# Unpacked twelve-word index rows for TensorE, and gathering ahead of adding in the relation stage of a four-layer graph network

## The diff under test

The four-word packed rows go. A row now has twelve words, one whole number in each: eight words for the six half-chunk values of a unit (source tiles or source places) and four for its three chunks (destination tiles or places). Four tables are made, one for each kind of stage, with the two parts of a row shifted against each other, so that one row holds what the gather of unit u+2 and the add of unit u need (u+2 and three back in the weighted sums). A unit costs one load of twelve registers where it cost one of four; each value is used as it was loaded. Each stage brings its table to SBUF itself. In the relation stage a step loads 24 words for the factors and four words twice for the adds, and TensorE's order becomes: spread the factors of step h+1, then add step h.

```diff
-def load_unit(s, pe, table, unit, slot):
-    pe.reg_load(s.unit_regs[slot * WORDS:(slot + 1) * WORDS], table[0:1, bass.ds(unit * WORDS, WORDS)])
-def unit_word(s, pe, slot, word):
-    return pe.snap(s.unit_regs[slot * WORDS + word], min_val=0, max_val=(1 << 30) - 1)
-def field(nc, value, n, bits, most):
-    if n:
-        value = value // (1 << n * bits)
-    return nc.s_assert_within(value % (1 << bits), 0, most, skip_runtime_bounds_check_because="the packed fields are tiles and places")
...
+def bring_table(sp, s, dram, done):
+    sp.dma_start(s.table[:, :], row_of(dram[0:P * UC * ROW])).then_inc(done, 16)
+def load_row(s, pe, row, rows=1):
+    pe.reg_load(s.unit_regs[0:rows * ROW], s.table[0:1, bass.ds(row * ROW, rows * ROW)])
+def tile_at(s, pe, n):
+    return pe.snap(s.unit_regs[n], min_val=0, max_val=TILES - 1)
+def place_at(s, pe, n):
+    return pe.snap(s.unit_regs[n], min_val=0, max_val=PLACE_MAX)
...
                 def gather(i, ahead, u):          # neighbour sums
-                    load_unit(s, pe, s.tabs[0], i * 6 + (ahead * 6 + u), u)
-                    tiles = src_tiles(nc, s, pe, u)
+                    load_row(s, pe, i * 6 + (ahead * 6 + u))
...
-                                             s.xp[:, bass.ds(tiles[c * Q + q], 1), :], start=q == 0, stop=q == Q - 1)
+                                             s.xp[:, bass.ds(tile_at(s, pe, c * Q + q), 1), :], start=q == 0, stop=q == Q - 1)
...
-                        place = places[c]
+                        place = place_at(s, pe, BLOCK_WORDS + c)
...
                 def spread_nodes(i, ahead, h):    # relation stage
-                    for n in range(2):
-                        load_unit(s, pe, s.tabs[0], unit + n, h * 2 + n)
+                    load_row(s, pe, unit, 2)
...
                 def add(i, h):
+                    for n in range(2):
+                        pe.reg_load(s.unit_regs[n * CHUNK_WORDS:(n + 1) * CHUNK_WORDS],
+                                    s.table[0:1, bass.ds((i * 6 + (h * 2 + n)) * ROW + BLOCK_WORDS, CHUNK_WORDS)])
...
                     for h in range(H):
-                        add(i, h)
                         if not (final and h == H - 1):
                             spread_nodes(i, (h + 1) // H, (h + 1) % H)
+                        add(i, h)
```

More of the change, by code:

```diff
@@ L48 @@
 ROWS = SLOTS * P
-WORDS = 4
-TILE_BITS = 5
-PLACE_BITS = 12
+BLOCK_WORDS, CHUNK_WORDS = 8, 4
+ROW = BLOCK_WORDS + CHUNK_WORDS
+AHEAD = 2
+BACK = 3
+SPARE = 8
 UC = -(-UNITS // P)
@@ L363, in count_phase @@
         bank_i = sb("bank_i", [P, UC * UN * Q], I32)
-        bank_f = sb("bank_f", [P, UC * UN * Q])
+        d_place = sb("d_place", [P, UC * UN * Q])
+        s_place = sb("s_place", [P, UC * UN * Q])
         s_f = sb("s_f", [P, UC * UN * Q])
[L366 to L369, removed]
+        scaled = sb("scaled", [P, UC * UN * Q])
+        none = sb("none", [1, SPARE * ROW], I32)
+        unit_s = sb("unit_s", [P, UC, BLOCK_WORDS], I32)
+        unit_p = sb("unit_p", [P, UC, BLOCK_WORDS], I32)
+        unit_d = sb("unit_d", [P, UC, CHUNK_WORDS], I32)
+        unit_o = sb("unit_o", [P, UC, CHUNK_WORDS], I32)
         d_lin = sb("d_lin", [P, UC * UN], I32)
@@ L380, in count_phase @@
         s_fill = sem("fill")
+        s_none = sem("none")
         blocks = lambda t: t[:, :].rearrange("p (c n) -> p c n", n=UN * Q)
@@ L391, in _ @@
                 sp.wait_ge(s_tabs, 1)
-                for n in range(2):
-                    sp.dma_start(d.tabs[n].rearrange("(p w) -> p w", p=P), tab[n][:, :, :].rearrange("p c w -> p (c w)")).then_inc(s_out, 16)
+                for table in (d.tab_sum, d.tab_soft, d.tab_gate, d.tab_rel):
+                    sp.dma_start(row_of(table[0:SPARE * ROW]), none[:, :]).then_inc(s_none, 16)
+                sp.wait_ge(s_none, 64)
+                for table, blocks_of, back_b, chunks_of, back_c in (
+                        (d.tab_sum, unit_s, 0, unit_o, AHEAD), (d.tab_soft, unit_s, 0, unit_o, AHEAD + BACK),
+                        (d.tab_gate, unit_p, AHEAD + BACK, unit_d, 0), (d.tab_rel, unit_s, 0, unit_d, 0)):
+                    rows = lambda back: table[back * ROW:(back + P * UC) * ROW].rearrange("(p c w) -> p c w", c=UC, w=ROW)
+                    sp.dma_start(rows(back_b)[:, :, 0:BLOCK_WORDS], blocks_of[:, :, :]).then_inc(s_out, 16)
+                    sp.dma_start(rows(back_c)[:, :, BLOCK_WORDS:], chunks_of[:, :, :]).then_inc(s_out, 16)
                 sp.dma_start(d.chunk_d.rearrange("(p w) -> p w", p=P), d_lin[:, :]).then_inc(s_out, 16)
-                sp.wait_ge(s_out, 48)
+                sp.wait_ge(s_out, 144)
             @block.tensor
@@ L417, in _ @@
                 dve.memset(blank[:, :], 0.0)
+                dve.memset(none[:, :], 0)
+                for tile in (unit_s, unit_p, unit_d, unit_o):
+                    dve.memset(tile[:, :, :], 0)
                 steps.done(dve.tensor_copy(iota_t[:, :], s.iota[:, 0:TILES]))
@@ L446, in _ @@
                 steps.done(dve.tensor_scalar(blk[:, :], blk[:, :], 1.0, None, ALU.subtract))
-                steps.done(dve.tensor_scalar(off_f[:, :], blk[:, :], 41.0, None, ALU.mult))
-                steps.done(dve.tensor_copy(blk_i[:, :], off_f[:, :]))
+                steps.done(dve.tensor_scalar(scaled[:, :], blk[:, :], 41.0, None, ALU.mult))
+                steps.done(dve.tensor_copy(blk_i[:, :], scaled[:, :]))
                 steps.done(dve.tensor_scalar(d_i[:, :], blk_i[:, :], 10, None, ALU.logical_shift_right))
@@ L452, in _ @@
                 steps.done(dve.scalar_tensor_tensor(s_f[:, :], d_f[:, :], -float(TILES), blk[:, :], ALU.mult, ALU.add))
-                for value, places, table, part in ((d_f, off_f, 0, 1), (s_f, bank_f, 1, 0)):
-                    steps.done(dve.tensor_scalar(places[:, :], value[:, :], 13.0, None, ALU.mult))
-                    steps.done(dve.tensor_copy(bank_i[:, :], places[:, :]))
+                per_chunk = lambda t: t[:, :].rearrange("p (c n q) -> p c n q", n=UN, q=Q)[:, :, :, 0]
+                for value, place in ((d_f, d_place), (s_f, s_place)):
+                    steps.done(dve.tensor_scalar(scaled[:, :], value[:, :], 13.0, None, ALU.mult))
+                    steps.done(dve.tensor_copy(bank_i[:, :], scaled[:, :]))
@@ L457, in _ @@
                     steps.done(dve.tensor_scalar(bank_i[:, :], bank_i[:, :], 6, None, ALU.logical_shift_right))
[L458 to L477, removed]
@@ L478, in _ @@
-                for n in range(2):
-                    pack(tab[n][:, :, UN], tiles, TILE_BITS)
+                    steps.done(dve.tensor_copy(place[:, :], bank_i[:, :]))
+                    steps.done(dve.tensor_scalar(place[:, :], place[:, :], float(512 - PER_BANK * PITCH), None, ALU.mult))
+                    steps.done(dve.scalar_tensor_tensor(place[:, :], value[:, :], float(PITCH), place[:, :], ALU.mult, ALU.add))
+                dve.tensor_copy(unit_s[:, :, 0:UN * Q], blocks(s_f))
+                dve.tensor_copy(unit_p[:, :, 0:UN * Q], blocks(s_place))
@@ L480, in _ @@
+                dve.tensor_copy(unit_d[:, :, 0:UN], per_chunk(d_f))
+                dve.tensor_copy(unit_o[:, :, 0:UN], per_chunk(d_place))
                 dve.tensor_copy(d_lin[:, :].rearrange("p (c n) -> p c n", n=UN), per_chunk(d_f)).then_inc(s_tabs, 1)
@@ L759, in keys_phase @@
         s_in = [sem(f"in{g}") for g in range(SEGS)]
-        s_turn, s_lanes, s_weight, s_tab = (sem(n) for n in ("turn", "lanes", "weight", "tab"))
+        s_turn, s_lanes, s_weight = (sem(n) for n in ("turn", "lanes", "weight"))
         s_out = [sem(f"out{r}") for r in range(RING)]
@@ L767, in _ @@
                     sp.dma_start(s.edge[:, g * SEG:(g + 1) * SEG, :], fields[:, g * SEG:(g + 1) * SEG, :]).then_inc(s_in[g], 16)
-                for n in range(2):
-                    sp.dma_start(s.tabs[n][:, :], row_of(d.tabs[n][0:UNITS * WORDS])).then_inc(s_tab, 16)
                 for g in range(SEGS):
@@ L777, in _ @@
                     sp.wait_ge(s_out[r], 48 * (SEGS // RING))
-                sp.wait_ge(s_tab, 32)
             @block.scalar
@@ L882, in neighbour_sums @@
         s_keys = [sem(f"keys{h}") for h in range(2)]
-        s_hot_t, s_hot_d, s_rows, s_msg, s_added, s_sum, s_step = (sem(n) for n in ("hot_t", "hot_d", "rows", "msg", "added", "sum", "step"))
+        s_hot_t, s_hot_d, s_rows, s_msg, s_added, s_sum, s_step, s_tab = (sem(n) for n in ("hot_t", "hot_d", "rows", "msg", "added", "sum", "step", "tab"))
         with nc.Block() as block:
@@ L886, in _ @@
             def _(sp):
+                bring_table(sp, s, d.tab_sum, s_tab)
                 with sp.Fori(0, TURNS) as i:
@@ L912, in add @@
                     pe.wait_ge(s_msg, i * 6 + (u + 4))
-                    places = dst_places(nc, s, pe, u)
                     for c in range(UN):
-                        place = places[c]
+                        place = place_at(s, pe, BLOCK_WORDS + c)
```

(46 more changed lines are left out.)

## What the kernel has to compute

```python
def sage_mean(x):            # layer 0, twice
    agg = segment_sum(x[src], dst)
    return x @ W_self + agg / maximum(deg, 1) @ W_neigh + b

def relation(x):             # layer 1
    h2 = einsum('nrj,rjo->nro', relu(einsum('ni,rij->nrj', x, weight1) + bias1), weight2)
    return relu(segment_sum(h2[src, rel_type] * norm, dst) + bias2)

def gated(h):                # layer 2
    gate = silu(edge_attr @ W1.T + b1) @ W2.T + b2
    gate = gate + sum(emb[z[src]] * (emb[z[dst]] @ adaptW.T), -1)
    agg = segment_sum(gate * h[dst] * (cw * node_mult[dst]), src)
    return layernorm(h + agg / clip(segment_sum(node_mult[dst], src)))

def softmax_layer(x):        # layer 3
    a = exp(e - segment_max(e, dst)[dst]); a = a / segment_sum(a, dst)[dst]
    return elu(segment_sum(x[src] * a, dst))
# x = x + layer(relu(layernorm(x))) four times
```

## Baseline

| what | value |
|---|---|
| time, median of 2 runs | 8179.42 us (8174.45 to 8184.4) |
| profiled execution, its own time | 8173.43 us |
| profiled execution, span | 8171.7 us |
| TensorE matmul busy | 5826.3 us (71%) |
| VectorE busy | 3918.6 us (48%) |
| ScalarE busy | 2078.9 us (25%) |
| GpSimd busy | 2597.1 us (32%) |
| TensorE clock granted, mean | 0.526 of full |

### Profiler output for the unedited kernel

The page is one execution under the profiler, slowest core; times in us unless marked ns, Lnnn a source line. Parts: engine busy times, 40 slices in busy tenths (PEclk is TensorE's granted clock), DMA queues, the critical chain, the costliest instruction groups (busy, mean ns, idle before and its releaser), DMA issues. The chain is left out here.

```text
span 8171.7 us, 149163 instructions
## 1 busy us (share of the span) xinstructions
PE 5826.3 (71%) x31049; PEld 3517.6 (43%) x31055; DVE 3918.6 (48%) x13832; ACT 2078.9 (25%) x6254; POOL 2597.1 (32%) x3473
## 2 busy tenths in 40 slices
PE   1777772777776777776777777655777777677777
PEld 1555441444444444444555555433444444344443
DVE  6544441222222222221777777655555555655555
ACT  0222220111111111111444444432222222222222
POOL 0777771000000000000777777642222222222222
PEclk9655665555555555555555555555555555555555
DMA  7111118111110111100665555793111111000100
GB/s 181 40 39 38 39 37 47 33 32 33 32 33 25 33 32 33 32 32 28 149 147 146 145 146 145 124 103 62 51 50 47 51 50 47 29 32 32 33 32 28
DMA packets 709968, 500.09 MB, mean 61 GB/s; under 512 B 435165, under 2 KB 620966, under 8 KB 709800
## 3 DMA queue, kind: packets, MB, share of 16 engines
q1 hardware_dynamic: 579428, 444.43, 20.4%
q0 software_dynamic: 62464, 51.45, 5.5%
q10 hardware_dynamic: 68036, 3.70, 0.9%
HBM read 407.85 MB, written 91.05 MB: 61 GB/s over the span
## 5 line engine op out<-in xcount | busy, mean ns | idle before, releaser
L1441 POOL DMA_INDIRECT rels_rows<-table_r,rels_stage x1134 | 1135.3, 1001 | 3172.2 <-ACT rels_stage L1491 2862.5
L904 PE MATMUL sum_rows<-xp,sum_hot_t 128*128 x4536 | 1029.2, 304 | 502.1 <-issue 496.4
L964 DVE TENSOR_SCALAR sum_hot_d<-iota_b,edge 128x128 bf16<-128x128 bf16 x2268 | 392.8, 249 | 1590.6 <-PE sum_acc L918 1590.6
L1039 PE MATMUL sum_acc<-sum_msg,sum_hot_e 128*128 128x98 bf16 x3402 | 885.9, 260 | 46.3 <-issue 14.9
L904 PEld LDWEIGHTS sum_rows<-xp,sum_hot_t 128*128 128x128 bf16 x4536 | 473.4, 104 | 996.8 <-issue 593.5
L945 ACT CAST sum_msg<-sum_rows 128x441 bf16<-128x441 f32 x756 | 400.8, 530 | 1899.0 <-PE sum_rows L904 1899.0
L744 POOL DMA_INDIRECT sorted<-sort_edge,sort_at x816 | 783.1, 960 | 279.5 <-issue 249.3
L1468 PE MATMUL rels_acc<-rels_scaled,rels_hot_d 128*128 128x48 f32 x2268 | 527.5, 416 | 423.7 <-ACT rels_scaled L1503 421.5
L1041 PE MATMUL sum_acc<-sum_msg,sum_hot_e 128*128 128x49 bf16 x3402 | 749.5, 220 | 0.0
L1026 PE MATMUL sum_rows<-xp,sum_hot_t 128*128 x2268 | 516.4, 304 | 256.9 <-DVE sum_full L1159 153.3
L1468 PEld LDWEIGHTS rels_acc<-rels_scaled,rels_hot_d 128*128 128x128 f32 x2268 | 498.1, 330 | 453.1 <-issue 453.1
(11 more groups left out here) (343 smaller groups left out, 8378.3 us busy)
## 6 DMA issues: line engine op xcount, KB each, us to landing
sum_keys<-lane_row SPq DMA_DIRECT2D x504, 288.0 KB
rels_weights<-weight_row SPq DMA_DIRECT2D x189, 384.0 KB
rels_keys_s<-lane_row SPq DMA_DIRECT2D x189, 192.0 KB
rels_keys_d<-lane_row SPq DMA_DIRECT2D x189, 192.0 KB
sorted<-sentinel SPq DMA_DIRECT2D x9, 3528.0 KB, 28.9
gates<-rels_gate_out SPq DMA_DIRECT2D x189, 147.0 KB, 2.1
sum_full<-gates SPq DMA_DIRECT2D x378, 73.5 KB
rels_gate<-sorted SPq DMA_DIRECT2D x189, 144.0 KB
```

The costliest lines, as they stand in the source:

```text
L904: last = pe.matmul(rows[b][:, c * WIDE:(c + 1) * WIDE], hot_t[h][q][:, b * UN + c, :], s.xp[:, bass.ds(tiles[c * Q + q], 1), :], start=q = ...
L964: last = dve.tensor_scalar(hot_d[h][:, c, :], s.iota_b[:, :], s.edge[:, bass.ds(i * TURN + (h * HALF + c), 1), LANE_D], None, ALU.is_equal)
L1039: pe.matmul(acc[:, bass.ds(place, PITCH)], hot_e[h][q][:, b * UN + c, :], msg[u][:, c, 0:PITCH], start=False, stop=False, skip_group_check ...
L1441: pool.indirect_dma_start(rows[h][:, u, :], None, d.table_r, bass.IndirectOffsetOnAxis(ap=stage[h][:, u:u + 1], axis=0)).then_inc(s_rows[h ...
```

## A guess before measuring

The prediction took TensorE's sequencer to set the pace of the sum stages and VectorE's key fetch that of the relation stage. 8179 minus 60 for each part gave 8060 us, range 7640 to 8500.

## On the chip

Run time went down by 2.9%.

The changed kernel takes 7944.43 us (7944.38 to 7944.47, 2 runs) against 8179.42 us; the ratio is 0.9713, 95% interval 0.9671 to 0.9754. It is faster by 235 us. The profiled span went from 8171.7 to 7942.6 us, so the traces have 229.1 us to account for.

| stage | before, us | after, us | difference |
|---|---|---|---|
| neighbour sums 1 | 1,135.4 | 1,096.1 | -39.3 |
| neighbour sums 2 | 1,137.7 | 1,095.8 | -41.9 |
| relation stage | 1,703.4 | 1,656.7 | -46.7 |
| gated sums | 1,312.1 | 1,238.8 | -73.3 |
| softmax sums | 1,141.4 | 1,096.3 | -45.1 |

What follows compares the result with a forecast made beforehand.

Steps and rivals of the forecast that it cites:

- 60 us from the sum stages: Four sum stages: a net saving of 0.04 us a unit over 1,512 units, some 60 us.
- That the sequencer and not the array sets the pace: Sum stages: TensorE's instruction issue limits them; 0.66 us issue idle and about 1.6 us register work a unit.
- The size of the load: Sum stages: twelve words take 332 to 996 ns; 660 ns assumed, so 0.33 us more a unit.
- The size of the saving: Sum stages: addresses without divisions and remainders save 0.3 to 0.6 us a unit; about 0.37 assumed.
- The loop that the prediction named: Relation stage: VectorE's key fetch hangs on the gate output three steps earlier; 8.03 us a step instead of 8.46.
- The relation stage: TensorE's 2.2 us wait a step for scaled rows leaves the loop; about 80 us over 189 steps, counted as 60.
- The larger tables: Tables of unpacked rows: they cost a few microseconds.
- The way to the other side: Sum stages: load grows with every word, 0.66 us more against 0.37 saved; 440 us lost, 8560 us; slower chance 0.28.

## Afterwards

### Why the prediction was right in its way and short in its size

The prediction was 8060 us, in a range of 7640 to 8500, as 60 us from the sum stages and 60 from the relation stage; the kernel took 7944 us, 235 us less than before.

**The main cause.** In the four sum stages TensorE's sequencer, the part that runs its instructions and so loads and works out the addresses of the matmuls, sets the pace, and the new rows spare it more work on a unit than they add. The old kernel with loads of twelve words instead of four, and nothing else, lost 774 us in those stages, 0.512 us for each of 1,512 units, where a load grew by 0.516 us. The changed kernel has the same long loads and is 974 us faster in those stages than that run: this is what leaving out the divisions and remainders gave, 0.64 us a unit. The difference of the two, 200 us, is what the sum stages gained.

**That the sequencer and not the array sets the pace** was said from 0.66 us of issue idle a unit and about 1.6 us of register work. That alone did not show it, since a unit took 3.00 us; but in the steady part of the first neighbour sum the old kernel's trace has no pause above 0.11 us between the sequencer's instructions, and the step held on both sides: the longer load in the old kernel came out as longer units, and with the load cut to 591 ns after the change each neighbour sum fell from 1,096 to 999 us.

**The size of the load** was left open between 332 and 996 ns and taken as 660. It is 849 ns, 0.19 us worse than that middle: a load of four, eight, twelve and 24 words, starting on a multiple of four, took 332, 591, 849 and 1,619 ns, about 258 for each four words.

**The size of the saving** is the step that failed. The prediction named 0.3 to 0.6 us a unit and took 0.37, below the middle of its own range and without a reason; it was 0.64. A gather address was put at 57 to 92 ns, in case a register copy remained, and came to 53 ns without one: 6 x (127 - 53) = 0.44 us from the gathers alone. The adds' other addresses give 2 x (102 - 49) + 3 x (57 - 52) = 0.12 us. Instructions that cut the first field out of a word were not counted; in the first neighbour sum of the old kernel they are these:

```profile
L830 PEldq FUSED_REGOPS  x564: 41/97/106, 1376.7 to 2510.5; - x188
L830 PEldq MOVE  x191: 29/29/35, 1374.7 to 2507.2; - x191
```

One in each unit takes about 97 ns; of the rest, half the units have one of 41 ns and half a MOVE of 29. Together they take 49.6 us, 0.13 us a unit, of which one place address of 0.05 us stays. The three parts, 0.44, 0.12 and 0.08 us, come to 0.64 for a unit of the neighbour sums, where the run with the long loads alone lies 0.62 us a unit above the changed kernel. The two errors, 0.19 us too little for the load and 0.27 too little for the saving, run against each other; what was left, 0.13 us instead of 0.04, made 200 us out of the 60 forecast. In this there was luck: with the load as it was and the saving as forecast, the sum stages would have lost 0.15 us a unit, about 220 us, and the kernel would have become slower.

**The relation stage** was put at 60 us and gave 47. The loop that the prediction named, in which the loads of VectorE's keys (the row numbers behind its one-hot matrices) wait for the gate output three steps earlier, is there: VectorE, rid of its wait for ScalarE, waited longer for its keys (145.9 us from 4000 to 5100 us, where it had been 89.4). Between 4000 and 5000 us the step was put at 8.03 us and came to 8.12. With the new order alone the kernel took 0.996 of its time before, with the new rows alone 0.973; in that steady part either brought 0.24 to 0.26 of the 0.33 us gained a step, and with either VectorE waited no more for ScalarE and about as long for its keys as with both (136 and 138 us against 132.5, from 4000 to 5000 us). With the keys asked for a step earlier the wait for them vanished, yet the step only fell to 7.97 us: GpSimd then issued its six row fetches almost without a break. Over the whole stage the halves give 23.5 and 27.3 us alone and 46.7 together. That they seem to add up comes from the last steps, up to the stage's end at about 5,590 us in the kernel before: there either half alone lost 12 us and both together 1.5, in one trace each, and why stays open.

**The larger tables** were put at a few microseconds. All time outside the five stages grew by 17 us, 8.3 of them ahead of the first gather; what of this the tables cost was not separated.

**The way to the other side** named, that the load grows with every word and the sum stages lose 440 us, was nearer on the load than the forecast: 849 ns against the 996 it took. It failed on the saving, 0.64 us a unit, which was larger than the load's growth of 0.52. Its 8560 us lay outside the stated range.

### What to carry to other kernels

Where matmul addresses are data, lay the sequencer's own instructions of one pass end to end and look at the gaps between them, not at their sum alone: here they were only 58% of the time, but no gap was longer than 0.11 us, so every nanosecond of address work counted, and idle time of the array moved about without telling what was lost. A run in which only the load is longer then settles it: 0.516 us more load made a unit 0.512 us longer. Before one packs indices to save loads or unpacks them to save arithmetic, both are to be priced on the chip: here a field cut out of a word cost about 75 ns, and four more words in a load 258. When a wait is taken out of a loop, look for the engine with the least slack behind it, since that is where the gain ends.

### What the runs showed of the hardware

A register load from SBUF that starts on a multiple of four words and brings whole groups of four costs by the group: 332, 591, 849 and 1,619 ns for four, eight, twelve and 24 words. The 24-word loads of the changed kernel's relation stage:

```profile
L829 PEldq TENSOR_LOAD <-table x173: 1613/1619/1852, 3903.0 to 5397.7; - x173
```

Rows of nine words cost 847 ns where they started on a multiple of four and 2,167 ns, about 240 ns a word, at the other starts. A load of three words took 774 ns, more than twice that of four, and never less than 762, though a quarter of these loads started on a multiple of four. So a word that does not fill a group costs about as much as a whole group: the ninth word brought 591 ns to 847. The three unused words of a twelve-word row cost nothing that the trace shows, and leaving them out made the kernel 1,648 us slower than with them.

In the neighbour sums TensorE's sequencer took 53 ns for an address from a whole value and 127 ns for one with a division and a remainder, and from one register instruction to the next, with a matmul issued between them, about 80 ns passed. GpSimd's indirect row fetches, of 128 rows each, started 1.33 us apart in the mean once the keys came early and the fetches set the step.

The Trainium skill, in "Runtime: NRT & Kernel Launch", section "Instruction fetch mechanics", puts a register load from HBM at about 200 ns a register, even in bulk. No run here loads from HBM; from SBUF the unaligned loads come near that figure, with about 240 ns a word, and the aligned ones are far below it, 332 ns for four registers.
